# A feature-interaction kernel: the dense copy cut into one piece per tile, and loads issued five tiles ahead

### What is the reference?

```python
def reference(sparse_features, dense_features):   # (16384, 26*128), (16384, 128)
    B = sparse_features.shape[0]
    emb = sparse_features.reshape(B, 26, 128)
    gram = jnp.einsum('bfd,bgd->bfg', emb, emb)
    interactions = gram[:, _IU, _JU]              # np.triu_indices(26, k=1)
    return jnp.concatenate([sparse_features, interactions, dense_features], axis=1)
```

### Which lines change?

Two things change in SyncE's program. The dense copy of a group becomes eight copies of 128 rows, each issued directly behind the store of its tile. And after the store of tile u the load of tile u+5 is issued instead of that of tile u+6; its slot was last used by tile u-3, so it waits for an older store. At the start all eight slots are still loaded at once. What the other engines do is unchanged.

```diff
-AHEAD = 6
+AHEAD = 5
...
-    dense_g = dense.rearrange("(g b) n -> g b n", g=groups)
-    out_g = out.rearrange("(g b) n -> g b n", g=groups)
+    dense_t = dense.rearrange("(t p) n -> t p n", p=P)
...
+            def store(g, u):
+                sp.wait_ge(packed[u % 2], START + earlier(g, u) + 1)
+                sp.dma_start(out_t[g * SLOTS + u][:, 0:row_w], row_buf[:, u, :]).then_inc(stored[u], 16)
+                sp.dma_start(out_t[g * SLOTS + u][:, row_w:], dense_t[g * SLOTS + u]).then_inc(dense_copied, 16)
+
             def group(g, first=False, last=False):
                 for u in range(SLOTS):
-                    sp.wait_ge(packed[u % 2], START + earlier(g, u) + 1)
-                    sp.dma_start(out_t[g * SLOTS + u][:, 0:row_w], row_buf[:, u, :]).then_inc(stored[u], 16)
+                    store(g, u)
                     if not (first and u + AHEAD < SLOTS or last and u + AHEAD >= SLOTS):
                         load(g, u + AHEAD)
-                sp.dma_start(out_g[g][:, row_w:], dense_g[g]).then_inc(dense_copied, 16)
...
-            sp.wait_ge(dense_copied, 16 * groups)
+            sp.wait_ge(dense_copied, 16 * tiles)
```

### What does the profiler show before the change?

One profiled execution on the slowest core, in us unless ns is written; L12 is line 12 of the kernel. 1 busy time (PEld: TensorE's weight loads), 2 busy tenths in 40 slices (PEclk: granted clock), 3 DMA queues, 4 the chain that ended last, 5 costly groups with the idle time before them and its releaser, 6 DMA issues.

```text
span 1211.5 us, 81259 instructions
## 1 busy us (share of the span) xinstructions
PE 825.2 (68%) x36096; PEld 778.2 (64%) x36096; DVE 448.4 (37%) x642; ACT 504.7 (42%) x769; POOL 439.4 (36%) x3206
## 2 busy tenths in 40 slices
PE   4687676766776677766775767667667676776762
PEld 4677666666666666666675757567667666665662
DVE  2344333433433333333333333334343343433331
ACT  2355343433434444443444434434344343443431
POOL 0354333433433334334333333333333433433342
PEclk8899888888989888888888888988898898887986
DMA  9599999979999999999999999999899999999997
GB/s 391 227 396 405 424 414 367 419 296 423 415 358 419 351 420 387 399 416 349 418 386 393 417 361 418 357 403 418 306 423 366 411 424 367 418 354 418 414 365 271
DMA packets 53515, 466.05 MB, mean 385 GB/s; under 512 B 4352, under 2 KB 20736, under 8 KB 20736
## 3 DMA queue, kind: packets, MB, share of 16 engines
q1 hardware_dynamic: 53504, 465.91, 95.6%
HBM read 226.49 MB, written 247.79 MB: 391 GB/s over the span
## 4 chain that ended last, share of the span: by engine, by line
DMA 67%; SPq 21%; PE 6%; issue 3%; POOL 1%; ACT 0%; DVE 0%; POOLq 0%; DVEq 0%
DMA out_dram<-row_buf 65%; SPq L104 16%; SPq L99 5%; PE turned_ps L131 3%; DMA row_buf<-sparse_dram 2%; PE gram_ps L146 2%; SPq L107 1%; POOL row_buf L249 1%; ACT gram L218 0%; DVE gram_rows L181 0%; DVE emb_t L176 0%; SPq L112 0%; ACT emb_t L209 0%; SPq L103 0%; SPq L98 0%
## 5 line engine op out<-in xcount | busy, mean ns | idle before, releaser
L131 PE MATMUL turned_ps<-ident,row_buf 128*128 128x128 f32 x3328 | 516.5, 326 | 333.6 <-DMA row_buf<-sparse_dram 321.5
L249 POOL COPY row_buf<-gram_rows 128x25 f32<-128x25 f32 (+24 forms) x3200 | 438.7, 202 | 755.2 <-DVE gram_rows L181 755.2
L131 PEld LDWEIGHTS turned_ps<-ident,row_buf 128*128 128x128 f32 x3328 | 477.8, 172 | 352.3 <-issue 342.6
L209 ACT COPY emb_t<-turned_ps 128x384 f32<-128x384 f32 x512 | 281.0, 549 | 530.1 <-PE turned_ps L131 529.5
L176 DVE COPY emb_t<-turned_ps 128x512 f32<-128x512 f32 (+1 forms) x512 | 319.2, 643 | 313.7 <-PE turned_ps L131 312.0
L146 PEld LDWEIGHTS gram_ps<-emb_t 128*32 128x32 f32 x32768 | 300.4, 109 | 60.9 <-issue 49.7
L146 PE MATMUL gram_ps<-emb_t 128*32 128x25 f32 x32768 | 314.0, 193 | 32.6 <-issue 15.2
L181 DVE STREAM_TRANSPOSE gram_rows<-gram 128x800 f32<-128x800 f32 x128 | 129.4, 1011 | 430.1 <-ACT gram L218 430.1
L218 ACT COPY gram<-gram_ps 128x400 f32<-128x400 f32 x256 | 222.4, 869 | 148.1 <-PE gram_ps L146 144.2
L209 ACT ACT_TABLE_LOAD x1 | 1.3, 1283 | 9.6 <-PE turned_ps L131 9.6
L192 DVE MEMSET emb_t<- 128x768 f32 x2 | 1.4, 698 | 1.3 <-PEq L262 1.2
## 6 DMA issues: line engine op xcount, KB each, us to landing
out_dram<-row_buf SPq DMA_DIRECT2D x128, 1826.5 KB, 26.1
row_buf<-sparse_dram SPq DMA_DIRECT2D x128, 1664.0 KB, 21.7
out_dram<-dense_dram SPq DMA_DIRECT2D x16, 512.0 KB
```

Of the source, the lines that this page charges most:

```text
L131: last = nc.tensor.transpose(at, row_buf[:, u, f * D:(f + 1) * D], ident[:, :])
L209: nc.scalar.copy(dst, src).then_inc(gathered[c % TBANKS], 1)
L249: last = nc.gpsimd.tensor_copy(row_buf[:, u, at:at + NL - f], gram_rows[u % 2][:, f, f + 1:NF])
```

### How long did it take before?

| what | before |
|---|---|
| measured time, median of 3 | 1212.06 us (1211.83 to 1216.19) |
| the profiled execution's own time | 1213.29 us |
| its span in the profile | 1211.5 us |
| busy: PE / VectorE / ScalarE / GpSimd | 68% / 37% / 42% / 36% |
| granted TensorE clock, mean | 0.867 of full speed |
| data queue, share of the 16 DMA engines' time | 95.6% |
| moved by the DMA engines | 466.05 MB, mean 385 GB/s |

### What was expected?

DMA engines were taken as the bound, fully busy at 419 GB/s except for a gap once per group. Sum: 1212 - 43 (gap) - 2 (end) + 8 (five ahead) = 1175 us, range 1152 to 1203 us with 8 chances in 10.

### Faster or slower?

The edit cost 1.2% of the run time.

| what | before | after |
|---|---|---|
| measured time, median | 1212.82 us (4 runs) | 1227.11 us (4 runs, 1224.73 to 1232.02) |
| ratio after / before | | 1.0118, 95% interval 1.0081 to 1.0156 |
| the profiled execution's own time | 1213.29 us | 1227.79 us |
| its span | 1211.5 us | 1226.0 us |
| granted TensorE clock, mean | 0.867 | 0.863 |

The change made the kernel 1.2% slower, where 3% faster was forecast. From the page of the kernel after: the data queue (packets, MB, share of 16 engines' time), the chain that ended last by engine and by line, and the DMA issues with their median us to landing.

What follows compares the result with a forecast made beforehand.

Steps and rivals of the forecast that it cites:

- 45 us of gain: Whole kernel: 43 us of DMA idle time behind the group copies plus perhaps 2 us at the end go.
- 8 us of cost: Start and end: loading five ahead costs about 4 us of missing transfer at each, nothing in between.
- The gap behind the group's copy: Once per group, behind the 1024-row copy: DMA idles about 2.9 us; removing it gains 2.9 x 15 = 43 us.
- Away from the copies the engines are fully busy at 419 GB/s: Stretches away from dense copies: DMA engines bound the kernel at 419 GB/s, while PE mostly idles for loads.
- just fits: Loop: landing 21.7 us plus about 21 us to packed fits five 9.0 us periods, 45 us; DMA stays fed.
- its way to slower: Loop: landing 27 us or queue refilled, 48 us per five tiles, about 1240 us; chance of over 0.5% slower 0.09.
- The start and the end: First reload comes one store later, and the last load does too: about 4 us of missing transfer each.
- The 2 us that were to be won there: End: perhaps 2 us more go, as the last group copy no longer stands behind the last store.
- The small costs of the pieces: 128-row pieces: no added bytes, issue as quickly as a store, same engine cost per row.

### Why was the prediction wrong?

The main cause of the measured outcome is the distance, loads issued five tiles ahead instead of six. With the dense copy in pieces and loads six tiles ahead the kernel takes 0.9971 of the time before; with loads five ahead 1.0118. Five ahead costs 1.5%, about 18 us; the pieces, which were to pay for everything, bring 0.3%, about 3 us. The forecast of 1175 us had the pieces at 45 us of gain and the distance at 8 us of cost. So of the 52 us between it and the 1227 us measured, about 42 are gain that wasn't there and about 10 are the distance.

**The gap behind the group's copy was counted as lost time, 2.9 us in each of 15 groups, 43 us.** This is the step that failed most. The numbers were read rightly: a store issue of 15.1 us and a DMA share of 0.42 from 555 to 560 us. But the share is a mean over 16 engines. In the gap fifteen of them had nothing to do, and one, about 6 us behind them, worked on without a pause; a slot isn't free and a tile isn't loaded before the last engine has done its part, so that one sets the pace. With the copy in pieces and still six ahead the share rose from 0.97 to 1.00 from 150 to 1050 us and the kernel won 3 us; the fifteen now ran 13 us ahead instead of 6, and packets grew longer (a load's from 532 to 572 ns). With all computing left out, the group copy took 1114.3 us and the pieces 1110.6: even there, with an issue of 13 us behind a copy and DMA engines that didn't pause in it, the two forms are 3.7 us apart.

**"Away from the copies the engines are fully busy at 419 GB/s" was taken as the limit.** 419 GB/s was the rate of a stretch in which fifteen engines ran ahead of the sixteenth: the last engine's lag fell from 8.6 to 5.6 us around the copy at 542 us and grew again to 7.7 us until the next. The mean from 150 to 1050 us was 390 before, 396 with pieces and six ahead, 389 after. Transfers alone ran at 423 for that whole stretch. The difference between 1206 and 1111 us, 96 us, is the price of computing beside the transfers. About 28 us of it fall before tile 24 is stored, where computing delays the first stores; 61 us lie between tiles 24 and 120, on the one late engine: 9.25 us a tile instead of 8.61. The Trainium skill, "SBUF — State Buffer", in its section on the two separate sides, says that a DMA cannot be slowed by a compute op. This case's runs differ as far as time goes, with these 61 us, and the measurement decides; which resource is shared they don't show.

**Loading five ahead "just fits": 21.7 us of landing and about 21 us from landing to packed within five tile periods of 9.0, 45 us, so the loop was to lose nothing.** This is the second step that failed: in the loop five ahead takes 9.44 us a tile where six ahead takes 9.25, 18 us from tile 24 to 120 where the forecast had none. The work was sized nearly right, 22.1 us from landing to the store's issue. Landing took 23.7 us on average, and from the store's issue to that of the next load went 1.4 us. That is 47.2 us, five periods of 9.44. The sum alone proves nothing: where each load is issued as soon as a tile is packed, it comes out as five periods whatever sets them. But it shows the two errors of the fit: the landing time of the kernel before was kept although it holds the wait in the queue, and a period of 9.0 us was used that already held the gain that never came. SyncE waited 887.6 us for packing in front of its stores, and never in the loop for an older store. The prediction had named this as its way to slower, landing at 27 us and 1240 us in all; the waiting came so, at half the loss, but the DMA engine that finishes last never ran dry, so it isn't shown that the fit is what costs.

**That the distance costs is shown, how it costs only in part.** It costs in every pairing: 1.5% with pieces, 0.7% with the group copy, 22 us without a dense copy (one run each), 1.7% with half of the products. With 12 of 25 packing copies left out, the changed kernel came from 1.0118 to 1.0035 with the same transfers. In the loop that is 0.08 of the 0.19 us a tile that five ahead costs, and with half of the products left out the cost is 0.13 us a tile instead of 0.19; so a shorter way from load to packed seems to help and doesn't take the cost away. The late engine, which sets the pace, had issued work for 13.6 us at least all the time after 250 us; a plain lack of work on it is not the reason. Nor is the load's issue, 1.17 us long in the changed kernel: without a dense copy it takes 0.35 us at both distances, and five ahead still costs 22 us. What changed on the late engine is that a load took 4.51 us instead of 4.28, while a store took the same. Why loads take longer there when they are issued at the moment of packing and not at the landing of a store stays open.

**The start and the end were given 4 us each.** At the start that was right: with pieces, tile 24 was stored 4.4 us later with five ahead than with six. At the end nothing was lost: from the store of tile 120 to the last packet it took 69.7 us after, 71.2 with pieces and six ahead, and 71.2 before. The 2 us that were to be won there by the cut of the copy are not seen in the pieces alone.

The small costs of the pieces were judged rightly. A 512-byte packet took 28 ns in pieces and 33 ns in the group copy, and the issues of 10 us and more are gone.

### What carries over to other kernels?

A DMA share under 1 says that some engines idle, not that the transfer waits: look whether the packets in the gap come one at a time, and how far the last of the engines' completions lies behind the others, before a gap is counted as gain. Here a gap of 2.9 us in each group was worth 3 us in all. Then take the engine that finishes last as the resource, and its time for a tile as the floor. When loads are issued behind stores, count the tiles that the chain from a load's landing to the next issue really spans, put in the landing time that the new queue will have, and leave the fit a margin; when SyncE waited for packing instead of for stores, this kernel lost 1.5%, though the engine that finished last never ran out of work.

### What did the runs show of the hardware that was not expected?

- One of the 16 DMA engines ran 6 to 14 us behind the rest in every kernel that computed, and 0.2 to 0.4 us in the two that only moved data (mean lag of the last behind the fifteenth, 250 to 1050 us).
- The lag builds up. With pieces and six ahead, the completions of one transfer lie within 3 us of each other up to 90 us, and some 16 us apart from about 250 us on. In that kernel the rate is 420 GB/s from 90 to 150 us and 396 from 150 to 1050.
- In 13 of 15 groups of the kernel before, the store right behind the 1024-row copy took 12 to 17 us to issue; in the other two the load behind it took 10 to 11 us. With transfers alone it is 12.5 to 15.5 us, and one such issue left no gap in the engines' work. The Trainium skill, "Perfetto Trace Analysis", section "DMA Instruction — HWDGE (DVE, Sync)", has the descriptors (the single copy orders for the DMA engines) generated within the issue and says that there can be more of them than fit in their buffer. A long issue behind a large copy agrees with that, with 12.97 us here.
- The Trainium skill, "Runtime: NRT & Kernel Launch", section "Instruction fetch mechanics", says that sequencers fetch their program by DMA and that a taken branch to a place outside the two pages at hand makes them fetch that page. If those fetches shared an engine with the data, they would be a reason for one late engine. The trace of the kernel before lists 11 instruction packets within its span, the last at 164 us, and the lag is still there at 1050 us, so no run shows it.
